# Gated cross-attention and FP4 feed-forward on 8 cores: FP4 rounding through 16-bit words, fp32 projections, and work moved between engines

**Profile.** How to read it: one execution, slowest core, us unless ns; L and a number is a source line. 1 busy time by engine, 2 the same in 40 slices (tenths; PEclk the granted TensorE clock), 3 DMA queues, 4 the chain that set the end, 5 groups by cost and what they waited for, 6 DMA issues and landing times.

```text
span 207.5 us, 3195 instructions; the slowest of 8 cores (204.2 to 207.5 us)
## 1 busy us (share of the span) xinstructions
PE 162.7 (78%) x984; PEld 87.7 (42%) x984; DVE 170.3 (82%) x314; ACT 112.6 (54%) x299; POOL 148.8 (72%) x119
## 2 busy tenths in 40 slices
PE   0036999864869596497937997999998999999893
PEld 0034943431636244344413443454544456554451
DVE  1569984885897969959889599998999999999772
ACT  2009153999798989967535244626344645362310
POOL 1203092998868697993878959989978999987410
PEclk9999999996699979759995799999999999999999
DMA  7899967067350803760082612653916227033022
GB/s 164 226 332 340 262 199 188 13 143 181 85 101 11 191 5 103 180 123 3 0 153 57 145 51 53 163 122 99 193 34 128 76 50 142 14 76 76 2 99 107
DMA packets 52609, 24.33 MB, mean 117 GB/s; under 512 B 35312, under 2 KB 50672, under 8 KB 52080
## 3 DMA queue, kind: packets, MB, share of 16 engines
q1 hardware_dynamic: 52592, 24.12, 48.1%
HBM read 14.42 MB, written 1.05 MB: 75 GB/s over the span
## 4 chain that ended last, share of the span: by engine, by line
PE 36%; ACT 16%; DVE 16%; issue 11%; POOL 10%; DMA 6%; SPq 3%; ACTq 0%; DVEq 0%; POOLq 0%
PE ps L610 12%; PE ps L636 9%; PE ps L580 6%; DMA early<-proj_dram 6%; ACT probabilities L714 5%; PE ps L500 5%; ACT ps L299 3%; DVE w_level L306 3%; PE ps L511 3%; DVE ps L273 3%; POOL w_halves L465 2%; PE ps L362 2%; ACT w_halves L703 2%; DVE w_level L313 2%; POOL projections L451 2%
## 5 line engine op out<-in xcount | busy, mean ns | idle before, releaser
L610 PE MATMUL ps<-wgu,fx_hi 128*128 128x512 f16 (+1 forms) x192 | 55.8, 373 | 3.0 <-DVE fx_lo L862 2.5
L461 POOL TENSOR_TENSOR w_level<-w_level,w_scale 128x1024 f32<-128x1024 f32 (+2 forms) x20 | 34.1, 1710 | 14.0 <-DVE w_level L313 13.9
L362 PE MATMUL ps<-ident,probabilities 128*128 128x128 f32 x124 | 21.6, 307 | 24.5 <-DVE probabilities L786 14.8
L465 POOL TENSOR_TENSOR w_halves<-w_level,w_halves 128x1024 f16<-128x1024 f32 (+2 forms) x20 | 35.9, 1804 | 4.4 <-ACT w_halves L703 4.2
L289 POOL TENSOR_TENSOR w_value<-w_raw,w_inverse 128x1024 f32<-128x1024 f32 (+2 forms) x20 | 34.0, 1698 | 5.6 <-DVE w_inverse L282 4.8
L610 PE MATMUL ps<-wgu,fx_lo 128*128 128x512 f16 (+1 forms) x96 | 35.7, 372 | 0.0
L299 ACT ACTIVATE ps<-w_value 128x512 f32<-128x512 f32 (+1 forms) x34 | 20.5, 602 | 23.0 <-DVE w_level L313 13.3
L636 PE MATMUL ps<-wd,projections 128*128 128x512 f16 x132 | 30.3, 379 | 1.9 <-DVE x L904 1.9
L306 DVE SCALAR_TENSOR_TENSOR w_level<-ps,w_value 128x512 f32<-128x512 f32 (+1 forms) x34 | 22.3, 655 | 8.9 <-ACT ps L299 7.1
L362 PEld LDWEIGHTS ps<-ident,probabilities 128*128 128x128 f32 x124 | 16.2, 157 | 31.3 <-issue 12.8
L610 PEld LDWEIGHTS ps<-wgu,fx_hi 128*128 128x128 f16 x192 | 18.8, 100 | 22.7 <-issue 3.2
(11 more groups left out here) (88 smaller groups left out, 267.8 us busy)
## 6 DMA issues: line engine op xcount, KB each, us to landing
w_raw<-w_all_dram SPq DMA_DIRECT2D x30, 256.0 KB, 3.9
projections<-proj_dram SPq DMA_DIRECT2D x2, 1024.0 KB, 12.7
early<-proj_dram SPq DMA_DIRECT2D x2, 1024.0 KB, 12.9
x<-x_dram SPq DMA_DIRECT2D x2, 512.0 KB, 4.6
out_dram<-xn SPq DMA_DIRECT2D x4, 256.0 KB, 2.1
w_raw<-w_all_dram SPq DMA_DIRECT2D x4, 192.0 KB, 2.6
context<-mask_dram SPq DMA_DIRECT2D x1, 256.0 KB, 7.5
context<-ctx_t_dram SPq DMA_DIRECT2D x1, 256.0 KB, 11.9
```

Of the source, the lines that this page charges most:

```text
L362: last = nc.tensor.transpose(ps[:, bank, c * P:(c + 1) * P], src[:, c * P:(c + 1) * P], ident[:])
L461: nc.gpsimd.tensor_tensor(level, level, per_block(w_scale[:, k % DEPTH], n), ALU.mult).then_inc(wqu["scaled"], 1)
L465: nc.gpsimd.tensor_tensor(w_half(k, 1), w_final(k), w_half(k, 0), ALU.subtract).then_inc(w_split, 1)
L610: last = nc.tensor.matmul(ps[:, 2 * (i % 2) + side, 0:n * P], a[:, t, c, :], wgu[:, side, u0:u0 + n, c, part], start=(c == 0 and first), s ...
```

**Timings so far.**

| what | value |
|---|---|
| time before, median of 3 runs | 210.27 us (209.4 to 210.8) |
| profiled execution, its own time | 209.44 us |
| its span, slowest core (core 3) | 207.5 us |
| spans of the 8 cores | 204.2 to 207.5 us |
| busy TensorE | 162.7 us (78%) |
| busy VectorE (DVE) | 170.3 us (82%) |
| busy ScalarE (ACT) | 112.6 us (54%) |
| busy GpSimd (POOL) | 148.8 us (72%) |
| mean granted TensorE clock, core 3 | 0.942 |

**Reference program.**

```python
def layernorm(x): return (x - mean(x)) / sqrt(var(x) + 1e-5)

def xattn(q, ctx, mask):                 # 16 heads of 32, 128 keys
    qh, kh, vh = heads(q @ w_q.T), heads(ctx @ w_k.T), heads(ctx @ w_v.T)
    s = where(mask == 0, -1e9, qh @ kh.T / sqrt(32))
    return merge(softmax(s) @ vh) @ w_o.T

GRID = [0, 0.5, 1, 1.5, 2, 3, 4, 6]
def fp4(a):                              # blocks of 16 along the last dimension
    scale = max(max(abs(block)) / 6, 1e-12)
    return nearest_in_GRID(abs(block) / scale) * sign(block) * scale

def ffn(x):                              # w_gate, w_up: [1408, 512]; w_down: [512, 1408]
    h = silu(fp4(x) @ fp4(w_gate).T) * (fp4(x) @ fp4(w_up).T)
    return fp4(h) @ fp4(w_down).T

x = x + tanh(g_xattn) * xattn(layernorm(x), ctx, mask)     # x: [2, 2048, 512]
x = x + tanh(g_ffn) * ffn(layernorm(x))
```

**Patch.** The value of a block's element is divided into an fp16 word in units of 455 * 2^-23; ScalarE rescales it in place to the grid 2^-14, one pass for a whole chunk; VectorE reads the word as a 16-bit integer and adds and subtracts 1.5 * 2^32, which leaves one bit of mantissa. The weights' levels go to PSUM as 16-bit words, and VectorE multiplies them by a coarse (bf16) and a fine (fp16) part of the block's scale, which gives the two fp16 halves. The small scale passes of the weights run on GpSimd. The activations' levels are rescaled on GpSimd as before.

The projections of x and of the attention's result are single fp32 products, the query in two halves of the rows; xt_lo, wq_hi, wq_lo, wo_hi, wo_lo, ot_hi and ot_lo are gone. Both layer norms are applied on ScalarE. The sums of the exponentials come from a VectorE reduction for tiles 0 and 1, and from the activation's accumulator for tiles 2 and 3. VectorE does every second copy of the transposed probabilities. The down products of the first two groups are copied by ScalarE and added to x1 by GpSimd; the spread of the inverses moves to GpSimd. The number of raw weight buffers goes from 3 to 4, NEG from -1e9 to -1e30, the orders of all five lists are new, and the loads begin with x, w_q, the first weight chunk, ctx, w_k.

```diff
-W_SCALE = 2.0 ** 8
+NEG = -1e30
+W_SCALE = 2.0 ** 5
...
+UNIT = 455.0 * 2.0 ** -23
+GRID = 2.0 ** -14
+WORD_MAGIC = 1.5 * 2.0 ** 32
...
-            nc.gpsimd.tensor_tensor(blocked(qu["value"][:, k % 2], n), blocked(src, n),
+            if k >= 2:
+                pool.wait_ge(taken, k - 1)
+            nc.gpsimd.tensor_tensor(by_place(qu["word"][:, k % 2], n), blocked(src, n),
                                     per_block(qu["inverse"][:, k % DEPTH], n), ALU.mult).then_inc(qu["divided"], 1)

-        def magic_of(act, stage, u, k, part, n):
-            qu = quantisers[stage]
+        def code(act, qu, k, codes, n):
             act.wait_ge(qu["divided"], k + 1)
-            if (stage, u) in before:
-                last_stage, last = before[stage, u]
-                act.wait_ge(quantisers[last_stage]["rounded"], last + 1)
-            nc.scalar.activation(ps[:, M_BANK, 0:n], qu["value"][:, k % 2, part:part + n], ACT.Abs, scale=MAGIC_SLOPE).then_inc(qu["magic_ready"], 1)
-        def raise_by_magic(dve, qu, u, k, part, n, used):
-            dve.wait_ge(qu["magic_ready"], u + 1)
             if k >= 2:
-                dve.wait_ge(used, k - 1)
-            nc.vector.scalar_tensor_tensor(out=qu["level"][:, k % 2, part:part + n], in0=ps[:, M_BANK, 0:n], scalar=MAGIC_BASE,
-                                           in1=qu["value"][:, k % 2, part:part + n], op0=ALU.max, op1=ALU.add).then_inc(qu["raised"], 1)
-        def round_off(dve, qu, u, k, part, n):
-            level = qu["level"][:, k % 2, part:part + n]
-            dve.wait_ge(qu["raised"], u + 1)
-            nc.vector.scalar_tensor_tensor(out=level, in0=ps[:, M_BANK, 0:n], scalar=MAGIC_BASE, in1=level,
-                                           op0=ALU.max, op1=ALU.subtract).then_inc(qu["rounded"], 1)
...
+        def level(dve, qu, k, codes, n, levels):
+            dve.wait_ge(qu["coded"], k + 1)
+            if k >= 2:
+                dve.wait_ge(qu["scaled"], k - 1)
+            nb = n // FP4_BLOCK
+            nc.vector.tensor_scalar(levels[:, k % 2, 0:ODD * nb].bitcast(I16), codes[:, k % 2, :, 0:nb].bitcast(I16), WORD_MAGIC, WORD_MAGIC,
+                                    ALU.add, ALU.subtract).then_inc(qu["leveled"], 1)
...
+        def w_levels(k):
+            units = CHUNKS[k][3]
+            return ps[:, Z_BANK, 0:chunk_size(k) // 2].bitcast(F16).rearrange("p (j u b) -> p j u b", j=FP4_BLOCK, u=units)
+        def w_sizes(small, k):

             units, width = CHUNKS[k][3:5]
-            return wqu["level"][:, k % 2, 0:units * width].rearrange("p (c u n) -> p c u n", u=units, n=P)
+            nb = width // FP4_BLOCK
+            a = small[:, k % DEPTH, 0:units * nb].rearrange("p (u b) -> p u b", u=units)
+            return a.unsqueeze(1).broadcast_to([P, FP4_BLOCK, units, nb])
...
-                def query(m):
-                    pe.wait_ge(wq_split, m + 1)
-                    pe.wait_ge(xt_split, NT)
-                    part = slice(m * P, (m + 1) * P)
+                def query(j):
+                    i, m = divmod(j, DC)
+                    if j == 0:
+                        pe.wait_ge(wq_loaded, 16)
+                    if m == 0:
+                        pe.wait_ge(x_copied, (i + 1) * NT // 2)
+                    if j % 2:
+                        bank_free(pe, x_bank, x_before, "query", j)
+                    elif j:
+                        pe.wait_ge(q_copied, j - 1)
+                    part, rows = slice(m * P, (m + 1) * P), slice(i * ROWS // 2, (i + 1) * ROWS // 2)
                     for c in range(DC):
-                        for w, a, first in ((wq_hi, xt_hi, True), (wq_hi, xt_lo, False), (wq_lo, xt_hi, False)):
-                            last = nc.tensor.matmul(ps[:, m, 0:ROWS], w[:, c, part], a[:, c, :], start=(c == 0 and first),
-                                                    stop=(c == DC - 1 and w is wq_lo))
+                        last = nc.tensor.matmul(ps[:, q_bank(j), 0:ROWS // 2], wq[:, c, part], xt[:, c, rows], start=(c == 0), stop=(c == DC - 1))
                     last.then_inc(q_done, 1)
...
-                def project_out(j):
-                    t, half = divmod(j, 2)
-                    if j == 0:
-                        pe.wait_ge(wo_split, DC)
-                    if half == 0:
-                        pe.wait_ge(ot_split, t + 1)
-                    for c in range(half * DC // 2, (half + 1) * DC // 2):
-                        for a, w, first in ((ot_hi, wo_hi, True), (ot_hi, wo_lo, False), (ot_lo, wo_hi, False)):
-                            last = nc.tensor.matmul(ps[:, X_BANK, :], a[:, c, :], w[:, c, :], start=(c == 0 and first),
-                                                    stop=(c == DC - 1 and a is ot_lo))
-                    if half == 1:
-                        last.then_inc(out_done, 1)
+                def project_out(t):
+                    if t == 0:
+                        pe.wait_ge(wo_loaded, 16)
+                    pe.wait_ge(o_ready, t + 1)
+                    bank_free(pe, x_bank, x_before, "project_out", t)
+                    for c in range(DC):
+                        last = nc.tensor.matmul(ps[:, X_BANK, :], ot[:, c, :], wo[:, c, :], start=(c == 0), stop=(c == DC - 1))
+                    last.then_inc(out_done, 1)
...
+                def x_normal(t):
+                    act.wait_ge(shift_ready, t + 1)
+                    nc.scalar.activation(prob[:, t], x1[:, t, :], ACT.Identity, bias=rstd[:, 2, t:t + 1],
+                                         scale=rstd[:, 1, t:t + 1]).then_inc(xn_ready, 1)
+                def xt_copy(t):
                     act.wait_ge(x_turned, t + 1)
...
-                def w_magic(u):
-                    k, part, n = w_part(u)
-                    magic_of(act, "w_magic", u, k, part, n)
-                def w_scale_of(k):
+                    nc.scalar.activation(v, ps[:, X_BANK, :], ACT.Copy).then_inc(v_copied, 1)
+                def w_code(k):
+                    word = wqu["word"][:, k % 2, 0:chunk_size(k)]
+                    act.wait_ge(wqu["divided"], k + 1)
+                    nc.scalar.activation(word, word, ACT.Copy, scale=GRID / UNIT).then_inc(wqu["coded"], 1)
+                def w_coarse_of(k):
                     n = chunk_size(k) // FP4_BLOCK
                     act.wait_ge(wqu["sized"], k + 1)
                     if k >= DEPTH:
-                        act.wait_ge(wqu["scaled"], k - DEPTH + 1)
-                    nc.scalar.activation(w_scale[:, k % DEPTH, 0:n], wqu["upper"][:, k % DEPTH, 0:n], ACT.Copy, scale=-W_SCALE / DOWN).then_inc(w_scale_ready, 1)
-                def w_hi_of(k):
-                    act.wait_ge(wqu["scaled"], k + 1)
-                    if k >= 2:
-                        act.wait_ge(w_turned[k % 2], 16 * (k // 2))
-                    nc.scalar.activation(w_half(k, 0), w_final(k), ACT.Copy).then_inc(w_hi_done, 1)
+                        act.wait_ge(w_split, k - DEPTH + 1)
+                    nc.scalar.activation(w_coarse[:, k % DEPTH, 0:n], wqu["upper"][:, k % DEPTH, 0:n], ACT.Copy,
+                                         scale=W_SCALE * UPPER_TO_SCALE).then_inc(coarse_ready, 1)
...
+                        total = {} if t < SUMMED else {"accum_out": den[:, t % 2, hd:hd + 1]}
                         last = nc.scalar.activation(prob[:, r, c * KEYS:(c + 1) * KEYS], ps[:, r, c * KEYS:(c + 1) * KEYS], ACT.Exp,
-                                                    bias=neg_max[:, t % 2, hd:hd + 1], scale=1.0, accum_out=den[:, t % 2, hd:hd + 1])
+                                                    bias=neg_max[:, t % 2, hd:hd + 1], scale=1.0, **total)
                     last.then_inc(exp_done, 1)
...
-                def p_copy(n):
+                def p_copy_act(i):
+                    n = 2 * i
                     act.wait_ge(p_turned, n + 1)
                     if n >= 4:
                         act.wait_ge(p_used, n // 4)
-                    nc.scalar.activation(pt[:, n % 4], ps[:, n % 4, :], ACT.Copy).then_inc(p_copied, 1)
...
+                def down_copy(i):
+                    act.wait_ge(down_done, i + 1)
+                    if i >= 2:
+                        act.wait_ge(added, i - 1)
+                    nc.scalar.activation(down_part[:, i % 2], down_bank(i), ACT.Copy, scale=gate_mul[:, 1:2]).then_inc(down_copied, 1)
...
+                    nc.gpsimd.tensor_scalar(wqu["upper"][:, k % DEPTH, 0:n], w_peak[:, k % 2, 0:n], PEAK_TO_UPPER, UPPER_MIN,
+                                            ALU.mult, ALU.max).then_inc(wqu["sized"], 1)
...
+                    size = w_size[:, k % 2, 0:n]
+                    pool.wait_ge(wqu["sized"], k + 1)
+                    nc.gpsimd.tensor_scalar(size, wqu["upper"][:, k % DEPTH, 0:n], W_SCALE * UPPER_TO_SCALE, None, ALU.mult).then_inc(size_ready, 1)
+                    pool.wait_ge(size_ready, k + 1)
+                    pool.wait_ge(coarse_ready, k + 1)
+                    if k >= DEPTH:
```

(148 more changed lines are left out.)

477 lines of the change are left out of this document (211 added, 266 removed).

**Estimate beforehand.** It took loading and projecting to bound the kernel until 36 us, attention shared by four engines to about 93, then TensorE in the feed-forward. Savings of 9, 11, 5 and 2 us made 27 of 210, giving 183 us (174 to 194).

**After the run.** Change in run time: +15.6%.

The changed kernel takes 242.04 us (median of 10 runs, 240.12 to 244.94) against 209.94 us for the kernel before (10 runs, 208.82 to 211.83): 1.156 times the time before, 95% interval 1.149 to 1.164. It is 32 us slower. The profiled execution took 240.44 us, its slowest core's span is 238.7 us, against 209.44 and 207.5 before.

What follows compares the result with a forecast made beforehand.

Steps and rivals of the forecast that it cites:

- its term for GpSimd: On GpSimd, the separate fp32 rescale and the fp32 subtraction of the weights go, so its busy time falls from 149 to some 95 us.
- Its rival to the slow side: 16-bit passes at one element a cycle cost 50 to 55 us against 45, VectorE bounds from 40 us, 213 us; slower 0.04.
- VectorE's new 16-bit passes: On VectorE, three 16-bit passes at about half the fp32 cost per element take some 33 us in place of 45.
- The start: Loading and projecting: queries start on their own weights and half of x, before the keys, so scores begin some 9 us earlier.
- the query products: In the projections before the scores, fp32 makes these products about 14 us in place of 10.4, estimated from the key rows.
- Attention: The stretch up to about 93 us: its 57 us lose about 11 with ScalarE and GpSimd relieved.
- The feed-forward: Last stretch: its slow fill (93 to 111 us) loses 5 us, its few stalls give 2, its matmuls keep their 94 us.
- the three terms: Savings over the whole kernel: 9 us before the scores, 11 in attention, 5 and 2 in the feed-forward, summed to 27.

**Why the prediction was wrong.**

The prediction said 183 us (174 to 194), faster; the kernel took 242.04 us, 32 us more than before.

**The main cause.** The division on GpSimd now writes 2-byte elements with a step of n/16 elements, and that takes 4.82 us for 1024 columns in place of 2.02. GpSimd is busy 62.7 us longer than with the words written in the order in which they are read (169.0 against 106.3 us), and the kernel is 51 us slower: with that order alone put back, it took 191.09 us, 0.907 of the time before. The same write put alone into the kernel before took that one from 211.06 to 249.29 us; there the 2-byte type without the step gave 211.19 us and the step with fp32 results 210.97, 0.999 and 1.002 of the time before.

**The step of the prediction that failed** is its term for GpSimd, "falls from 149 to some 95 us". It counted the passes that the diff takes away and gave the one that stays its old price, although the diff changes both its output's type and the order of its output. With the order put back GpSimd was at 106 us. So the count of passes was off by 11 us, and the price of the one remaining pass by a factor of 2.4, which is 63 us. Nothing in the trace of the kernel before prices that form: there, 2-byte results were written in runs of 128 or more (2.15 us for the low half of the weights), and runs of 4 were fp32.

**Its rival to the slow side** was the wrong one as well. It had VectorE's new 16-bit passes without the gain of their type, at one element a cycle, VectorE as the bound, and 213 us. Its price for them, 50 to 55 us, was also low: the two fp32 passes before took 44.9 us, and three at that rate are 67. The passes came out as the forecast itself had them: about 0.67 us for 1024 columns, 33.9 us in all (11.6, 11.3 and 11.0) against a forecast of 33, and VectorE at 132.8 us against 140. ScalarE was at 90.2 against some 80.

**Where the 32 us went.** Up to the first gate/up product of the feed-forward nothing changed in the end (97.1 us before, 98.3 after). But the slow division had already cost there what the rest of the change gives: with the order put back that product starts at 88.6 us. Against the kernel before, the loss is in the feed-forward, where each group's weights must be there before its matmuls: 137 us in place of 107. So of what the slow division costs, some 10 us fall before the feed-forward and 39 in it (137 against 97). GpSimd is full in it (9.84 us of 10 in 140 to 150 us) and TensorE stalls (2.6 us of 10 in 170 to 180). TensorE's clock adds to it. At the end of the profiled execution 12 down products took 3.15 us at a granted 0.81 of the full clock, against 2.59 us at 1.00 in the kernel with the order put back; over the last 38 us, at about 0.8 throughout, that is some 7 us, an estimate from the granted clock and these rows. The three cores of the same execution that were granted 0.96 there ended some 5 us before the slowest.

**The other terms**, read in the kernel with the order put back, whose span fell from 207.5 to 189.3 us. The start: the scores begin 5.5 us earlier (31.3 against 36.8 us), where the forecast had 9. The first query product starts at 14.1 us, and seven of the eight blocks of query products take 13.6 us of the 17.2 up to the scores; the other 3.6 us are the keys' products, woven between them, which the forecast hadn't counted there. It had 14 us for the query products, and all eight blocks take 15.5. That it came close is in part luck: it was called an estimate from the key products, 32 of 128 columns in 6.05 us, but by these the 64 query products of 256 columns would take 12 us at the same time for each product, or 24 at the same time for each column. Attention, from there to the first gate/up product: 57.3 us in place of 60.3, 3 us where 11 had been forecast. That term was mis-sized, because it looked at the load of ScalarE and GpSimd, and TensorE took their place. Both were relieved (ScalarE from 54.2 to 37.7 us in this stretch, GpSimd from 49.9 to 25.3), but of the chain that ended last TensorE now holds about 42 us there, where it had 14 and ScalarE 27 before, and from 40 to 80 us it is busy 36.2 us of 40, at a mean granted clock of 0.87. The feed-forward: 97.4 us in place of 107.1, where 7 us had been forecast for its fill and stalls together. So the three terms came to about 18 us and not 27. Without the main cause the kernel took 191 us, inside the range and 8 us above its centre, with the terms of start and attention too large by 3.5 and 8 us, and that of the feed-forward too small by 3.

**What to carry to other kernels.**

Price the form of each pass that stays, and not the number of passes alone: its type, and the step of its innermost index on the write as well as on the read. On GpSimd, a 2-byte result is better written contiguously (2.01 us for 1024 columns). Where a permutation was needed, a write of fp32 data (2.03 us here) or the read (2.87 us) carried it at a lower price than the 2-byte write (4.82 us). When one helper function serves every tile and chunk, as the division's does here, one changed index order in it can outweigh everything else in a large change, so it deserves its own small measurement.

**What the runs showed of the hardware.**

GpSimd's multiplication of 128x1024 fp32 elements, with the four cases of its result:

| result | contiguous | innermost step 64 elements |
|---|---|---|
| fp32 | 2.02 us | 2.03 us |
| fp16 | 2.01 to 2.02 us | 4.82 to 4.89 us |

The penalty belongs to the pair of a 2-byte element and a step, about 2.7 ns for each element of a partition's row ((4.82 - 2.02) us / 1024). With 512 columns and a step of 32 elements it is much the same (2.58 against 1.10 us). In fp32 the step is 256 bytes and free, in fp16 it is 128 bytes and costs, so a long step alone isn't what costs; why the 2-byte case does, and what shorter steps cost, no run here shows. It doesn't depend on the values (4820 ns both with many words below fp16's normal range and with nearly all of them in it), and it doesn't need VectorE at work beside it: the very first one, at 16.0 us, took 4.83 us with VectorE idle.
